# Pre-norm attention with an int8 feed-forward on one core: layer norm two batches ahead, softmax sums moved ahead of stack loads, other places for the side blocks

## Chip, core and metric

One core of a Trainium2 chip. The metric is the device time of one launch in microseconds, the median of several runs. In the profile TensorE's granted clock stands as a share of 2.4 GHz: 1.00 is 2.4 GHz, 0.50 is 1.2 GHz.

## What is computed

```python
x = L0_attn_x                                   # (8, 1024, 256), float32
x = x + attention(layernorm(x), Wq, Wk, Wv, Wo) # 16 heads of 16, RoPE, causal softmax
x = x + ffn(layernorm(x), rhs)                  # rows and rhs (256 x 256) quantised to int8
# attention: score = q k^T, masked, softmax(score / sqrt(16)), times v, times Wo^T
# ffn: round(lhs / lhs_scale) @ round(rhs / rhs_scale), times both scales;
#      lhs_scale = max|row| / 127, rhs_scale = max|column| / 127
```

## The kernel before

The kernel is written engine by engine, with hand-made semaphores. It goes through 8 batches of 1024 rows. A batch is `run(body)`, and it has 4 groups of 4 heads; a group has 12 steps (`COMBOS`: a half of the queries against a block of 128 keys, only the causal part). So a batch has 48 steps, and a step number t below means group t // 12, step t % 12 of it.

**The main work of a step.** TensorE makes the scores of the next step for 4 heads (`key_scores`, L541, in a ring of 3 PSUM banks), ScalarE takes exp of them (`exps`, L706), GpSimd zeroes the upper triangle of a block on the diagonal (`mask_diagonal`, L1135), and TensorE multiplies the step before with the values (`values`, L559, which waits for exps and mask). The softmax's maximum is found beforehand: TensorE makes bf16 scores with queries on the partitions (`max_scores`, L577, "fills", ring of 3 banks), VectorE reduces each fill (`take_max`, L841). `FILLS_AT` says how many fills a step of the group has: 4, 3, 3, 2, 4, 3, 4, 3, 4, 2, 5, 2; from step 7 of a group on they belong to the group after next. When a group's maxima are complete, they are negated, transposed through TensorE (side block "mx"), copied to `max_rows` by ScalarE and put by a DMA from ScalarE's queue into two extra rows of that group's `stack_q` (L746). The first scores of the group wait for it (`max_rows_placed`).

**Queries and keys** are split in three bf16 parts each and stacked (96 rows) so that one matmul gives an exact product. The parts go to HBM and come back as stacks: `store_parts` (L380), then `load_stack` (L399): six DMAs of 128 to 384 KB, 1.5 MB in all, per group.

**The side work.** Everything but attention itself is cut into small blocks that stand at steps given by hand in tables. `SIDE` places the blocks of TensorE, all through one PSUM bank: of the next batch "xt" (transposes of the normed x), "qk" (projections of q and k) and "v"; of the batch before "wo" (output projection), "tq" (transposed int8 rows) and "ff" (feed-forward). ScalarE empties xt, qk, v and mx after the exps of the step that follows; VectorE empties the others. `VECTOR_SIDE` places VectorE's part by step and by the number of the fill after which it stands: "stats", "aggr", "shift" (layer norm of x), "sums" (reciprocal of the softmax sums, L888), "scale" (attn times reciprocal), "add" (residual), "row_stats", "row_aggr", "shift_rows" (second layer norm), "amax" and "row_scale" (L932 to L941), "quantT", "finish". `SCALAR_SIDE` places "norm" (L752), "rows" (L762), "scaled" (L769, which waits for the inverse of row_scale) and "quant" on ScalarE, `POOL_SIDE` and `ROPE_AT` the powers (rstd), the joins and the 28 rope operations per half of the heads (L1110) on GpSimd. A piece of rope has 7 operations, and the first waits for the swapped pairs (`swap_pairs`, L373).

**SyncE's queue** is a list written out in `run(body)` (L437): each entry waits for its semaphores, then issues. `move_out` (L410, L412) takes a group's raw output and its sums off `o_raw`; `spread_recips` waits for the reciprocal, stores it to HBM and reads it back spread over partitions (L418, L425). All wait in line: an entry that waits holds up those behind it.

A body has flags: `tail` (there is a batch before), `ahead` (there is a batch after). Batch 0 is `FIRST`, batch 7 is `LAST`. Ahead of batch 0 a prologue norms batch 0, projects it, ropes it and takes the first maxima; behind batch 7 an epilogue finishes it.

## Time and profile before

| | |
|---|---|
| median of 3 runs | 1491.71 us (1486.98 to 1499.35) |
| profiled execution, its own time | 1491.35 us |
| its span, first to last instruction | 1489.6 us |
| granted TensorE clock, mean | 0.938 |
| TensorE, VectorE, ScalarE, GpSimd busy | 85%, 66%, 60%, 54% of the span |
| prologue, batch 0, batches 1 to 6, batch 7, epilogue | 114.2, 150.2, 170.4 to 172.4 each, 141.6, 56.7 us |
| DMA | 139.67 MB, mean 94 GB/s |

Times in the rows are microseconds from the span's start. PE is TensorE's matmuls, PEld its weight loads, DVE VectorE, ACT ScalarE, POOL GpSimd, SP SyncE; a q behind a name is that engine's own queue (issue of DMAs and waits). A batch is taken to begin with its first exp, and "steps 5 to 8" is the time from the first exp of step 5 to the first exp of step 8 on ScalarE. TensorE works one step ahead of ScalarE in scores, so its block of step t falls into the stretch of step t + 1.

### The profile page before, as it was taken

The numbers are of one execution on the slowest core, as the hardware profiler recorded it, in microseconds if no ns is written. First come the engines' busy times: TensorE is split into PE (matmuls) and PEld (weight loads), VectorE is DVE, ScalarE is ACT, GpSimd is POOL, SyncE is SP. The second block draws the span as 40 slices with busy tenths as digits, with TensorE's granted clock in tenths as the row PEclk, the third lists the DMA queues.
The fourth block names the chain that finished last, engine by engine and source line by source line (L and its number), as shares of the span: only waits on it lengthen the run. The fifth ranks groups of instructions, "written<-read, shape, count | busy, mean of one in ns | idle before, by whom it ended". The sixth has DMA issues, their size and how long they took to land.

```text
span 1489.6 us, 23300 instructions
## 1 busy us (share of the span) xinstructions
PE 1265.1 (85%) x8032; PEld 544.5 (37%) x8064; DVE 977.9 (66%) x1951; ACT 889.0 (60%) x1985; POOL 798.3 (54%) x822
## 2 busy tenths in 40 slices
PE   4478989798997989798997989988997989979844
PEld 2223334243442434243342434333442434424212
DVE  4087656668775686767776777767676677757514
ACT  2107656566775576565766666655765666746743
POOL 3782758247661858338581668528681476611212
PEclk9759999899998999999999999999998999989986
DMA  4355162812754164711736145621727127440130
GB/s 134 88 113 97 51 135 70 175 33 61 150 121 97 51 117 110 168 30 55 158 96 138 50 82 135 144 65 47 151 72 175 33 62 151 95 93 1 49 69 29
DMA packets 82404, 139.67 MB, mean 94 GB/s; under 512 B 11120, under 2 KB 63600, under 8 KB 76144
## 3 DMA queue, kind: packets, MB, share of 16 engines
q1 hardware_dynamic: 79216, 137.66, 40.5%
q8 instruction: 65, 1.06, 0.3%
q10 hardware_dynamic: 3072, 0.53, 0.2%
q14 instruction: 51, 0.42, 0.1%
HBM read 77.86 MB, written 34.08 MB: 75 GB/s over the span
## 4 chain that ended last, share of the span: by engine, by line
PE 45%; DVE 15%; ACT 13%; DMA 12%; POOL 7%; SPq 4%; issue 3%; ACTq 1%; POOLq 0%; DVEq 0%
PE o_bank L559 11%; PE scores L541 10%; DVE maxima L841 8%; PE max_bank L577 8%; DMA sums<-o_raw 7%; ACT probs L706 7%; PE side_bank L596 5%; PE side_bank L611 4%; SPq L399 4%; POOL parts L1110 3%; PE side_bank L601 3%; DMA k_scratch<-parts 2%; DMA stack_k<-k_scratch 2%; PE max_bank L574 2%; ACT xn L769 2%
## 5 line engine op out<-in xcount | busy, mean ns | idle before, releaser
L841 DVE TENSOR_REDUCE maxima<-max_bank 128x1 f32<-128x512 f32 (+4 forms) x1248 | 757.6, 642 | 353.6 <-PE max_bank L577 345.9
L706 ACT ACTIVATE probs<-scores 128x512 f32<-128x512 f32 (+3 forms) x1536 | 694.4, 495 | 366.0 <-PE scores L541 345.3
L541 PE MATMUL scores<-stack_q,stack_k 98*128 98x512 bf16 (+3 forms) x1536 | 502.2, 334 | 36.2 <-ACT probs L706 31.0
L577 PE MATMUL max_bank<-stack_k,stack_q 96*128 96x512 bf16 (+3 forms) x1536 | 464.0, 339 | 19.9 <-DVE maxima L841 16.2
L1135 POOL TENSOR_SCALAR_AFFINE_SELECT probs<-probs 128x512 f32<-128x512 f32 x256 | 163.4, 638 | 529.5 <-ACT probs L706 529.2
L559 PE MATMUL o_bank<-probs,v_unit 128*32 128x512 f32 (+3 forms) x3072 | 335.8, 510 | 6.3 <-ACT o_raw L716 4.1
L541 PEld LDWEIGHTS scores<-stack_q,stack_k 98*128 98x128 bf16 x1536 | 148.6, 98 | 338.3 <-ACT probs L706 228.0
L574 PE MATMUL max_bank<-mask,ident_b 128*128 128x128 bf16 (+1 forms) x704 | 171.0, 243 | 80.5 <-DVE maxima L841 66.3
L577 PEld LDWEIGHTS max_bank<-stack_k,stack_q 96*128 96x128 bf16 x1536 | 151.4, 100 | 157.7 <-DVE maxima L841 79.3
L574 PEld LDWEIGHTS max_bank<-mask,ident_b 128*128 128x128 bf16 x736 | 73.0, 99 | 150.1 <-DVE maxima L841 109.7
L559 PEld LDWEIGHTS o_bank<-probs,v_unit 128*32 128x32 f32 x3072 | 61.1, 108 | 132.9 <-ACT probs L706 67.2
L611 PE MATMUL side_bank<-wo,attn 128*128 128x256 f32 x256 | 73.0, 414 | 19.6 <-DVE attn L892 17.2
L1110 POOL TENSOR_TENSOR raw_q<-raw_q,cos_t 128x512 f32<-128x512 f32 x32 | 40.6, 1269 | 76.9 <-DMA swapped<-raw_q 69.3
L1110 POOL TENSOR_TENSOR swapped<-swapped,sin_t 128x512 f32<-128x512 f32 x64 | 81.3, 1271 | 0.0
L596 PE MATMUL side_bank<-xnT,wk 128*128 128x512 f32 x128 | 68.1, 619 | 14.2 <-ACT raw_k L731 12.8
L1110 POOL TENSOR_TENSOR parts<-rotated,parts 128x512 bf16<-128x512 f32 x64 | 74.1, 1158 | 0.0
L752 ACT ACTIVATE xt<-xt,shift,rstd 128x256 f32<-128x256 f32 x64 | 38.2, 607 | 58.0 <-DVE shift L882 57.8
L596 PE MATMUL side_bank<-xnT,wq 128*128 128x512 f32 x128 | 66.6, 607 | 2.7 <-ACT raw_q L731 1.4
L601 PE MATMUL side_bank<-wv,xnT 128*128 128x256 f32 x256 | 66.2, 383 | 2.7 <-ACT v_all L737 2.1
L611 PEld LDWEIGHTS side_bank<-wo,attn 128*128 128x128 f32 x256 | 51.6, 207 | 33.1 <-DVE attn L892 17.5
L888 DVE RECIPROCAL sums<-sums 64x128 f32<-64x128 f32 x16 | 15.1, 941 | 71.9 <-DMA sums<-o_raw 71.9
L762 ACT ACTIVATE xn<-res,shift,rstd 128x256 f32<-128x256 f32 x64 | 38.7, 610 | 28.7 <-DVE shift L925 28.5
(75 smaller groups left out, 1112.4 us busy)
## 6 DMA issues: line engine op xcount, KB each, us to landing
q_scratch<-parts SPq DMA_DIRECT2D x32, 384.0 KB, 2.6
k_scratch<-parts SPq DMA_DIRECT2D x32, 384.0 KB, 2.5
stack_q<-q_scratch SPq DMA_DIRECT2D x32, 384.0 KB, 6.3
stack_k<-k_scratch SPq DMA_DIRECT2D x32, 384.0 KB, 8.8
xt<-x SPq DMA_DIRECT2D x8, 1024.0 KB, 6.6
swapped<-raw_q SPq DMA_DIRECT2D x64, 128.0 KB, 3.6
swapped<-raw_k SPq DMA_DIRECT2D x64, 128.0 KB, 2.8
stack_q<-q_scratch SPq DMA_DIRECT2D x32, 256.0 KB, 6.8
```

Source lines behind the costliest of these rows:

```text
L399: sp.dma_start(stack[z][g][row:row + DK * times, :, :], src).then_inc(stack_loaded[g], 16)
L541: nc.tensor.matmul(scores[step % RING][:, 0:w], stack[1][g][0:STACK + 2, i, P * kb:P * (kb + 1)], stack[0][g][0:STACK + 2, i, q0:q0 + w], ...
L559: last = nc.tensor.matmul(o_bank[32 * i:32 * (i + 1), q0 - BANK * c:q0 - BANK * c + w], v_unit[g % 2][:, kb, i, :], probs[ci % PROB_TILES] ...
L574: nc.tensor.matmul(bank[:, :, kw - P:kw], ident_b[:, :], mask[:, 0:heads, :], start=True, stop=False, skip_group_check=True)
L577: last = nc.tensor.matmul(bank[:, i, :], stack[0][g][0:STACK, h0 + i, P * qb:P * (qb + 1)], stack[1][g][0:STACK, h0 + i, k0:k0 + kw], star ...
L596: last = nc.tensor.matmul(side_bank[:, :], (wq, wk)[z][:, k, P * h:P * (h + 1)], xnT[:, k, BANK * c:BANK * (c + 1)], start=(k == 0), stop= ...
L601: last = nc.tensor.matmul(half[:, s, :], xnT[:, k, P * (2 * n + s):P * (2 * n + s + 1)], wv[:, k, :], start=(k == 0), stop=(k == KH - 1))
L611: last = nc.tensor.matmul(half[:, s, :], attn[:, k, P * (2 * n + s):P * (2 * n + s + 1)], wo[:, k, :], start=(k == 0), stop=(k == KH - 1))
L706: nc.scalar.activation(probs[ci % PROB_TILES][:, i, 0:w], scores[step % RING][:, 0:w], ACT.Exp, scale=float(DK) ** -0.5).then_inc(exp_done, 1)
L841: nc.vector.tensor_reduce(maxima[:, part, qb, h0:h0 + heads], bank, AX.X, ALU.max)\
L1110: nc.gpsimd.tensor_tensor(*args).then_inc(rope_step, 1)
L1135: nc.gpsimd.affine_select(out=block_, in_=block_, compare_op=ALU.is_ge, fill=zero, base=0, pattern=[[0, GH], [1, P]], channel_multiplier=-1)\
```

## The change

- The norm of x runs two batches ahead: a new flag `second` (there is a batch b + 2) takes the place of `ahead` for stats, aggr, shift, power and norm; `load_x(b + 2)` stands behind the last xt block of the body; batch 1 is normed in the prologue. The xt blocks of the next batch move to steps 0 to 3.
- In SyncE's list only `load_stack(b, 2)` is left ahead of `move_out(b - 1, 3)`; the load of x and of stack 3 come later, stack 3 right behind `spread_recips(b - 1, 1)`. `load_stack(b + 1, 0)` comes ahead of `move_out(b, 0)`, and loads and swaps are in other places among each other.
- The tables are new: qk, wo and v blocks stand at steps 4, 8 and 10 of a group and step 0 or 2 (4 or 5 fills mostly), tq and ff between them; VectorE's side work is moved to fit; rope of the first half begins at step 6 instead of 14.
- A side block is issued whole, behind the fourth score matmul of the step, instead of in two halves behind the third and the fourth.
- The `sem_inc(passed, 1)` instructions between waits are gone.

```diff
 SIDE = {
-    7: ("mx", 0), 8: ("xt", 0), 9: ("xt", 1), 10: ("xt", 2), 11: ("xt", 3),
...
+    0: ("xt", 0), 1: ("xt", 1), 2: ("xt", 2), 3: ("xt", 3), 4: ("qk", 0), 7: ("mx", 0), 8: ("qk", 1),
+    10: ("qk", 2), 12: ("qk", 3), 16: ("wo", 0), 19: ("mx", 0), 20: ("wo", 1), 22: ("wo", 2), 24: ("wo", 3),
...
 VECTOR_SIDE = {
...
-    22: [(0, "shift_rows", 1), (1, "row_stats", 4), (2, "row_stats", 5), (3, "amax", 0), (4, "row_scale", 0)],
...
+    22: [(3, "add", 2)], 23: [(0, "amax", 0), (1, "row_scale", 0)],
...
 SCALAR_SIDE = {
-    7: [(1, "norm", 0), (2, "norm", 1)], 8: [(1, "norm", 2), (2, "norm", 3)], 9: [(1, "norm", 4), (2, "norm", 5)],
-    10: [(1, "norm", 6), (2, "norm", 7)],
+    44: [(1, "norm", 0), (2, "norm", 1)], 45: [(1, "norm", 2), (2, "norm", 3)], 46: [(1, "norm", 4), (2, "norm", 5)],
+    47: [(1, "norm", 6), (2, "norm", 7)],
 }
...
-ROPE_AT = {(0, 1): [0, 0, 2, 2, 2, 3, 2, 3, 2, 3, 2, 3], (0, 2): [2, 2] + [0] * (NC - 2),
-           (1, 2): [0] * 6 + [2, 2, 2, 1, 2, 1], (1, 3): [2, 2, 2, 1, 2, 2, 2, 1, 2, 1, 1, 0]}
+ROPE_AT = {(0, 0): [0] * 6 + [2, 2, 2, 1, 2, 2], (0, 1): [2, 1, 2, 2, 2, 1, 2, 2, 1, 1, 1, 0],
+           (1, 2): [0] * 6 + [2, 2, 2, 1, 2, 2], (1, 3): [2, 1, 2, 2, 2, 1, 2, 2, 1, 1, 1, 0]}
...
+        self.second = b + 2 < B
...
             def run(body):
                 b = body.b
-                if body.ahead and body.tail:
-
-                    load_x(b + 1)
                 if body.tail:
                     load_stack(b, 2)
-                    load_stack(b, 3)
                     move_out(b - 1, 3)
-                    load_residual(b - 1)
-                    spread_recips(b - 1, 1)
                 if body.ahead:
                     swap_pairs(b + 1, 0, 0, 0, body.emptied("qk", 0))
+                if body.tail:
+                    spread_recips(b - 1, 1)
+                    load_stack(b, 3)
+                if body.ahead:
                     swap_pairs(b + 1, 0, 0, 1, body.emptied("qk", 1))
                     store_parts(b + 1, 0, 0, 0)
                     swap_pairs(b + 1, 0, 1, 0, body.emptied("qk", 2))
+                if body.tail:
+                    load_residual(b - 1)
+                if body.second:
+                    sp.wait_ge(side_ready, body.used("xt", 3) + 1)
+                    load_x(b + 2)
...
                     store_parts(b + 1, 0, 1, 1)
                     load_stack(b + 1, 0)
+                move_out(b, 0, body if body.tail else None)
                 move_out(b, 1)
...
-                            if i >= GH - 2:
+                            if i == GH - 1:
                                 for kind, n in body.side(g, ci):
                                     element = b + 1 if kind in OF_NEXT else b - 1
-                                    if (i == GH - 1) == (kind == "mx"):
-                                        side_wait(kind, n, element, GROUPS * b + g + 1)
-                                    side(kind, n, body.use(g, kind, n), [i - GH + 2])
+                                    side_wait(kind, n, element, GROUPS * b + g + 1)
+                                    side(kind, n, body.use(g, kind, n))
...
             empty("mx", 0, len(PROLOGUE), 0, 0)
+            for s in range(SB):
+                normalise(1, s)
             run(FIRST)
```

SyncE's list at the head of batch 1, before (names as in the code; `res` is the residual, `rec_scratch` the reciprocals in HBM; the six rows of a stack load are cut to their first and last):

```order
L359 DMA xt<-x 128x8x256
L399 DMA stack_q<-q_scratch 48x1x4096
...
L399 DMA stack_k<-k_scratch 16x4096
L399 DMA stack_q<-q_scratch 48x1x4096
...
L399 DMA stack_k<-k_scratch 16x4096
L410 DMA attn<-o_raw 64x1024
L412 DMA sums<-o_raw 32x1x128
L431 DMA res<-x 128x8x256
L418 DMA rec_scratch<-sums 64x128
L425 DMA recips<-rec_scratch 128x1x1024
```

and in the changed kernel, whose line numbers are some lines lower:

```order
L392 DMA stack_q<-q_scratch 48x1x4096
...
L392 DMA stack_k<-k_scratch 16x4096
L402 DMA attn<-o_raw 64x1024
L404 DMA sums<-o_raw 32x1x128
L368 DMA swapped<-raw_q 64x512 x2
L410 DMA rec_scratch<-sums 64x128
L415 DMA recips<-rec_scratch 128x1x1024
L392 DMA stack_q<-q_scratch 48x1x4096
...
L392 DMA stack_k<-k_scratch 16x4096
L368 DMA swapped<-raw_q 64x512 x2
```

x and one stack have gone from ahead of the sums, and the second stack now stands between the spread of the reciprocals and the second swap of pairs.

VectorE in batch 1 around step 22, which has five fills (`TENSOR_REDUCE maxima` is a fill's maximum), before:

```order
L841 TENSOR_REDUCE maxima<-max_bank 128x1
L925 SCALAR_TENSOR_TENSOR shift<-mean_var,rstd 128x2
L841 TENSOR_REDUCE maxima<-max_bank 128x1
L908 BN_STATS stats<-res 128x6
L841 TENSOR_REDUCE maxima<-max_bank 128x1
L908 BN_STATS stats<-res 128x6
L841 TENSOR_REDUCE maxima<-max_bank 128x1
L932 TENSOR_REDUCE row_amax<-xn 128x2
L841 TENSOR_REDUCE maxima<-max_bank 128x1
L938 TENSOR_SCALAR row_scale<-row_amax 128x2
L941 RECIPROCAL row_inv<-row_scale 128x2
L841 TENSOR_REDUCE maxima<-max_bank 128x1
```

and in the changed kernel, steps 22 and 23 and the first fill of 24:

```order
L835 TENSOR_REDUCE maxima<-max_bank 128x1 x4
L895 TENSOR_TENSOR res<-side_bank,res 128x512
L835 TENSOR_REDUCE maxima<-max_bank 128x1 x2
L924 TENSOR_REDUCE row_amax<-xn 128x2
L835 TENSOR_REDUCE maxima<-max_bank 128x1
L930 TENSOR_SCALAR row_scale<-row_amax 128x2
L933 RECIPROCAL row_inv<-row_scale 128x2
L835 TENSOR_REDUCE maxima<-max_bank 128x4
```

Row_amax and row_scale stand one step later, in the step with two fills, and shift and statistics are no longer among the five.

## Rows read from the trace of the kernel before

**Rows 1.** The page, busy time by engine.
```profile
PE 1265.1 (85%) x8032; PEld 544.5 (37%) x8064; DVE 977.9 (66%) x1951; ACT 889.0 (60%) x1985; POOL 798.3 (54%) x822
```
**Rows 2.** Chain of waits in batch 5: start, us, what.
```profile
958.75 13.06 DMA sums<-o_raw
...
994.87 0.86 PE side_bank L596 x2
```
**Rows 3.** Timeline of SyncE's queue, head of batch 5: start, us, instruction.
```profile
947.81 0.49 SPq L359 DMA_DIRECT2D xt<-x  x1
950.47 1.85 SPq L399 DMA_DIRECT2D stack_q<-q_scratch  x3
...
972.88 0.49 SPq L418 DMA_DIRECT2D rec_scratch<-sums  x1
974.77 0.64 SPq L425 DMA_DIRECT2D recips<-rec_scratch  x1
```
**Rows 4.** Timeline of VectorE at step 5 of batch 5.
```profile
963.70 1.75 DVE L841 TENSOR_REDUCE maxima<-max_bank 128x1 f32<-128x384 f32 x3
971.91 0.94 DVE L888 RECIPROCAL sums<-sums 64x128 f32<-64x128 f32 x1 [6.46 <-DMA sums<-o_raw]
```
**Rows 5.** Busy time by stretch, steps 5 to 8: batches 0, 5, 7, all eight.
```profile
core 0: us, PE busy (x) PEld busy (x) DVE busy (x) ACT busy (x) POOL busy (x), PEclk, DMA share, GB/s
125.20:134.70 9.50, 8.40 (x58) 2.77 (x56) 8.98 (x28) 7.52 (x17) 2.33 (x2) 1.00 1.01 173
...
960.30:978.10 17.80, 10.47 (x56) 2.96 (x55) 10.47 (x31) 7.45 (x16) 2.93 (x3) 0.81 0.81 184
...
1302.40:1323.00 20.60, 9.94 (x58) 3.21 (x56) 7.99 (x15) 6.61 (x15) 1.27 (x2) 0.75 0.88 160
sum 144.00, PE 82.09 PEld 23.82 DVE 80.22 ACT 59.20 POOL 21.16; mean PE 10.26 PEld 2.98 DVE 10.03 ACT 7.40 POOL 2.65
```
**Rows 6.** The same, steps 20 to 26: batches 0 and 5, all eight.
```profile
174.10:189.10 15.00, 14.63 (x113) 5.84 (x112) 11.15 (x22) 10.39 (x26) 14.77 (x15) 1.00 0.23 70
...
1020.90:1047.00 26.10, 21.09 (x130) 9.49 (x129) 19.28 (x40) 14.02 (x32) 21.53 (x22) 0.93 0.13 42
...
sum 187.70, PE 156.27 PEld 68.89 DVE 141.06 ACT 108.28 POOL 141.87; mean PE 19.53 PEld 8.61 DVE 17.63 ACT 13.54 POOL 17.73
```
**Rows 7.** Timeline of VectorE at step 22 of batch 5.
```profile
1036.57 0.67 DVE L932 TENSOR_REDUCE row_amax<-xn 128x2 f32<-128x512 f32 x1
...
1037.76 0.85 DVE L938 TENSOR_SCALAR row_scale<-row_amax 128x2 f32<-128x2 f32 x1
```
**Rows 8.** Timeline of ScalarE at step 24 of batch 5.
```profile
1038.85 0.60 ACT L769 ACTIVATE xn<-xn,magic,row_inv 128x256 f32<-128x256 f32 x1 [2.75 <-DVE row_inv L941]
```
**Rows 9.** Busy time: steps 26 to 36 of batch 0, 8 to 12 and all of batch 5.
```profile
189.10:227.70 38.60, 34.49 (x199) 13.08 (x198) 20.74 (x38) 21.35 (x48) 23.49 (x25) 0.91 0.71 138
...
978.10:991.10 13.00, 11.69 (x92) 5.58 (x91) 7.63 (x14) 10.58 (x26) 1.27 (x2) 1.00 0.09 23
...
949.20:1119.60 170.40, 154.21 (x1005) 67.58 (x1008) 121.65 (x243) 110.66 (x248) 99.44 (x101) 0.97 0.43 101
```
**Rows 10.** The page, DMA issues of max_rows: count, KB, median us to landing.
```profile
stack_q<-max_rows ACTq DMA_DIRECT2D x64, 8.0 KB, 1.9
```
**Rows 11.** The max_rows transfers issued at 1070.0 and 1070.6, under stack 1's load.
```profile
DMA to landing us min/median/max: 6.9/7.2/7.4
```
**Rows 12.** DMA issues, a stack load's last piece: alone (1050:1060), queued (1062:1069).
```profile
stack_k<-k_scratch SPq DMA_DIRECT2D x1, 128.0 KB, 8.9
...
stack_k<-k_scratch SPq DMA_DIRECT2D x1, 128.0 KB, 10.0
```
**Rows 13.** Chain of waits in the epilogue: the spread of the reciprocals.
```profile
1442.22 8.32 DMA recips<-rec_scratch
```
**Rows 14.** Timeline of ScalarE at the end of the prologue.
```profile
110.97 1.24 ACTq L746 DMA_DIRECT2D stack_q<-max_rows  x2
114.23 2.45 ACT L706 ACTIVATE probs<-scores 128x512 f32<-128x512 f32 x5 [3.28 <-PE scores L541]
```
**Rows 15.** Groups by line: one rope operation on GpSimd.
```profile
L1110 POOL TENSOR_TENSOR raw_q<-raw_q,cos_t 128x512 f32<-128x512 f32 x32 | 40.6, 1269 | 76.9 <-DMA swapped<-raw_q 69.3 <-ACT probs L706 7.6
```

90 lines of the change are left out of this document (40 added, 50 removed), and 7 rows, old and new, of the table SIDE.

## The prediction

> **What bounds the kernel now.** I read the page first: TensorE is busy 85% of the span [rows 1]; no other engine is near that, so what can be won is TensorE's idle time and the time it runs at its lower clock. Then the chain of waits of one middle batch, and the timelines of SyncE's queue and VectorE at the place where the chain leaves TensorE. The chain sits 13.06 us on the transfer of the softmax sums [rows 2]. The queue shows why: before the sums it has issued the next x (1 MB) and two stack loads of 1.5 MB each [rows 3], and they land in order. VectorE finishes its maxima at 965.45 and waits 6.46 us for the sums [rows 4]; the max banks fill and TensorE stops.
>
> Then I cut each batch by the exp steps (48 per batch) and asked for the busy time of the stretches. "Steps 5 to 8" takes 9.50 us in the first batch, which has no sums to wait for, 17.80 us in batch 5 and 20.60 us in the last, with TensorE granted 0.81 and 0.75 of its clock [rows 5]. The second hole is steps 20 to 26: 15.00 us for 14.63 busy in batch 0, 26.10 us for 21.09 busy in batch 5 [rows 6]. There VectorE runs row_amax and row_scale of the row norm among the five maxima of one step [rows 7], and ScalarE waits 2.75 us for the inverse with the next exps queued behind it [rows 8]. Elsewhere little is idle: 1.3 us of 13.0 in steps 8 to 12 [rows 9].
>
> **The change, part by part.** The sum is made against the profiled execution's own 1491.35 us (span 1489.6 and 1.75 around it); the median of the three runs is 1491.71, so the same scale.
>
> (a) Sums ahead of loads. Only the load of stack 2 is left ahead of the sums. Its first piece is issued at 950.47, three pieces per 1.85 us [rows 3]; the last of the six, some 3.2 us on, lands 8.9 us after its issue, as such a piece does with nothing before it [rows 12]: 962.5. The sums land about 2 us later, 964.5. VectorE gets there at 965.45 today [rows 4], and later after the change, because the four xt blocks and qk 0 now stand in steps 0 to 4. So the wait goes whole, and what is late next is TensorE itself. All eight stretches sum to 144.00 us [rows 5]; at 9.50 each they would be 76.0: **-68.0**. This holds the wait and the slow clock behind it, because batch 0 has neither. In the last batch nothing is put ahead of the wait, and I leave 1 us of it: **+1**.
>
> (b) The row chain spread out. Row_amax and row_scale leave the step with five maxima for one with two, and statistics move likewise. In steps 20 to 26 the stretches sum to 187.70 us with 156.27 busy; less batch 0's 0.37 idle, 31.1 us are idle [rows 6]. In four batches the busy time is also about 1.65 us above the 19.3 to 19.4 us of the others at full clock (21.09 for batch 5, [rows 6]), 6.6 in all. Ends: 0 and -37.7. The dependence (row_amax, row_scale, inverse, ScalarE) stays as long as it was and only its neighbours thin out, so I take two thirds: **-25**.
>
> (c) Batch 0, steps 26 to 36: 38.60 us for 34.49 busy at clock 0.91 [rows 9]. There stack loads stood before the swaps of pairs in the queue, and these are now apart. Ends 0 and -5.8; I take **-4**.
>
> (d) Norm two batches ahead. Eight norms of batch 1 go into the prologue, behind the first max_rows and before the first exp. ScalarE's DMA issue ends there at 112.21, the first exp starts at 114.23 [rows 14]; eight activations at the 0.49 us of an exp there (2.45 for five) are 3.9, of which 2.0 fit the gap: **+2**. Ends 0 and +4. The statistics and GpSimd's power of that batch lie beside the 37 maxima or the rope and cost nothing. Inside a batch the norms move from steps 7 to 10 to steps 44 to 47, where TensorE has as little work beside four exps and two norms: 1.3 us idle there [rows 9] becomes about 1.3 here, no gain, no loss. Batch 6 has no norm at all any more: **-1.5**.
>
> (e) Whole side blocks. Same matmuls; the pair of qk takes 0.86 us per half [rows 2] in one piece or two. With three score banks ScalarE runs dry earlier within such a step, but a step with a heavy block is TensorE's anyway: I take 0. The ends: outside its two holes batch 5 is idle for 170.40 - 154.21 - 7.33 - 5.01 = 3.9 us [rows 5, 6, 9], and if halves caused an eighth of that, -3 over six batches; one half of 0.86 us exposed per batch would be +5.
>
> (f) What the load of stack 3 now collides with. It moves behind the reciprocal and its spreading. Count from R, the reciprocal in step 5: its store is issued at R + 1.0, the spread at R + 2.9 (971.91, 972.88, 974.77 in [rows 3, 4]), the first piece of stack 3 at R + 3.5. Without queueing the last piece lands 12.1 us on, R + 15.6; behind a spread that takes 8.32 us [rows 13] and with the 10.0 us of a queued piece [rows 12] it is R + 21.2. Into that time falls the max_rows transfer of step 7. Usually it lands in 1.9 us [rows 10]; issued under a stack load it took 6.9 to 7.4 [rows 11], that is until the load was over. The Trainium skill (DMA: Bandwidth & Descriptors, section "Queues, rings and completion order") says that a DMA engine takes turns between queues packet by packet; by that rule the small transfer from ScalarE's queue would slip through in some 2 us and term (f) would be 0, the sum 10.5 lower. The trace does not agree here, and I go by the rows. TensorE needs max_rows when step 11 opens, at R + 17.8: steps 5 to 12 took 9.50 + 13.00 us [rows 5, 9], less the 4.7 before R and the 3.2 of xt blocks gone, plus two qk blocks of 1.73. Landing at R + 16.6 to 22.2 costs 0 to 4.4 us per batch; I take 1, nearer the low end, since the spread covers only part of the queues' work: 6 x 1 = **+6**. The last batch has no qk blocks, so it needs them at R + 14.3: 2.3 to 7.9, I take **+4.5**.
>
> (g) Rope earlier. Swap qk 1 is queued behind that same stack 3, so GpSimd's eighth rope operation starts about 5 us late. Behind it stand the diagonal masks for which TensorE's value matmuls wait, and steps 13 to 15 carry no side block now, so GpSimd (two ropes of 1.27 us [rows 15] and a mask per step) has little time to catch up. By my count mask 13 is 1 us late. Ends 0 and 3 per batch; I take 1: **+6**.
>
> Sum: 1491.35 - 68.0 + 1 - 25 - 4 + 2 - 1.5 + 6 + 4.5 + 6 = 1412.35, say **1412**. The sem_inc instructions taken out are worth nothing here: they stood behind waits.
>
> **Rivals.** A, everything pays and nothing new waits: -68 - 37.7 - 5.8 + 2 - 1.5 gives 1380. For it: the new order is spaced evenly, and a max_rows transfer that finds no load in its way lands in 1.9 us [rows 10]. Against: the transfers of (f) do overlap by count. (The skill's rule above would put (f) at 0 and so speaks for A.)
> B, only the sums pay: the row chain waits at its new place as at the old, (b) is 0, so 1437. For it: GpSimd's rstd, ScalarE's exps and VectorE still hand over three times per pair of rows, and the inverse keeps its distance of two steps from ScalarE's use.
> C, the change does not do what it says: the sums stay late because VectorE waits instead on the spread or TensorE on max_rows for just as long. Then (a) is lost, 1412 + 68 = 1480, within 1%. Against it: the sums' landing and VectorE's arrival are apart by some 5 us after the change.
> D, slower: stack 3 is late by its own length. Place: TensorE at step 11 waiting for max_rows, then for masks. Price: 13.2 us of a stack load in flight (3.2 us of issue and 10.0 for the last piece [rows 3, 12]), 2.1 us for busy time at the low clock (10.47 against 8.40 in [rows 5]), and 4 for GpSimd's three late ropes: 19.3 x 7 = 135, less the 16.5 already in (f) and (g): 1412 + 119 = 1531. It makes the kernel slower by over 1% from a delay of some 16 us per batch on: 79 us of gain and 15 us of that 1%, by 7, on top of the 2.4 already in. Against: the longest path I can build ends 4.4 us after R + 17.8.
>
> **How the numbers follow.** Forecast 0.50 (own range 1395 to 1430), A 0.24, B 0.18, C 0.04, D 0.04. The range goes from A to a little over B, 1380 to 1440, and leaves out C, D and part of A. About 1% is what a measurement of this kernel tells from no change; faster by over that holds the forecast, A and B: 0.92; within it C: 0.04; slower D: 0.04.
>
> **What would show it.** Right: VectorE's reciprocal of step 5 no longer waits for the sums; steps 5 to 8 take about 9.5 us plus qk 0's 1.7, at full clock; a middle batch takes 157 to 160 us instead of 170.4 [rows 9]. Right for (b): ScalarE's wait for row_inv falls under 1 us and steps 20 to 26 show about 2 us idle. For (f): max_rows of step 7 takes 6 to 12 us to land and TensorE's first scores of the next group wait about 1 us for it, more in the last batch. For (g): value matmuls that wait for GpSimd around steps 13 to 15. Wrong: a wait of over 5 us per batch on any of max_rows, swapped or rstd, or a batch that still takes over 165 us.

## The result, and the profile after

| | before | after |
|---|---|---|
| median | 1495.53 us (1486.98 to 1500.36) | 1373.57 us (1371.27 to 1375.26) |
| ratio to before | | 0.9189, 95% interval 0.9139 to 0.9239 |
| span of the profiled execution, mean clock | 1489.6 us, 0.938 | 1373.5 us, 0.959 |
| prologue, batch 0, batches 1 to 6, batch 7 | 114.2, 150.2, 170.4 to 172.4, 141.6 us | 117.4, 142.1, 152.6 to 157.6, 131.7 us |

The kernel got 8.1% faster. The forecast of 1412 and its range, 1380 to 1440, were both too slow: the direction was right, the size 38 us short.

The page after, busy time by engine, and TensorE's granted clock in 40 slices (tenths). Against [rows 1] TensorE is busy 38 us less in the same number of matmuls, and its clock is at 9 in every slice from the fifth to the last two, which hold the end of batch 7 and the epilogue.

```profile
PE 1227.5 (89%) x8032; PEld 547.3 (40%) x8064; DVE 994.9 (72%) x1951; ACT 874.9 (64%) x1985; POOL 796.1 (58%) x822
PEclk9857999999999999999999999999999999999976
```

SyncE's queue at the head of batch 5 after (start, us, instruction), which answers to [rows 3]: the last three of the six pieces of stack 2, the sums, a swap, the reciprocals, and only then stack 3 (its first three pieces).

```profile
879.38 1.81 SPq L392 DMA_DIRECT2D stack_k<-k_scratch  x3
886.48 0.52 SPq L402 DMA_DIRECT2D attn<-o_raw  x1
887.04 0.59 SPq L404 DMA_DIRECT2D sums<-o_raw  x1
896.53 1.14 SPq L368 DMA_DIRECT2D swapped<-raw_q  x2
898.59 0.47 SPq L410 DMA_DIRECT2D rec_scratch<-sums  x1
900.43 0.65 SPq L415 DMA_DIRECT2D recips<-rec_scratch  x1
901.54 1.85 SPq L392 DMA_DIRECT2D stack_q<-q_scratch  x3
```

VectorE at step 5 there, against [rows 4]: the 6.46 us in brackets are gone.

```profile
897.02 0.69 DVE L835 TENSOR_REDUCE maxima<-max_bank 128x1 f32<-128x512 f32 x1 [0.20 <-PE max_bank L570]
897.63 0.94 DVE L881 RECIPROCAL sums<-sums 64x128 f32<-64x128 f32 x1
```

Busy time by stretch after: steps 5 to 8 of batches 0, 5 and 7 and the sum of all eight (columns as in [rows 5]). 144.00 us became 77.30, at full clock; a projection block of q is now in seven of them. The windows shown for the changed kernel begin 0.8 to 0.9 us ahead of the exps that they are named for (those of the experiments up to 0.5 us); their lengths are right, and with exact starts TensorE's busy time in the sums below differs by at most 0.4 us.

```profile
129.60:139.50 9.90, 9.54 (x66) 3.73 (x65) 5.86 (x10) 7.97 (x17) 0.79 (x2) 1.00 0.77 139
...
892.00:901.90 9.90, 9.54 (x66) 3.70 (x62) 6.68 (x12) 7.92 (x17) 2.37 (x3) 1.00 0.15 34
...
1196.10:1204.30 8.20, 7.84 (x62) 2.98 (x61) 6.86 (x13) 7.33 (x15) 0.84 (x2) 1.00 0.04 6
sum 77.30, PE 74.46 PEld 28.95 DVE 52.57 ACT 62.85 POOL 17.52; mean PE 9.31 PEld 3.62 DVE 6.57 ACT 7.86 POOL 2.19
```

The same, steps 20 to 26, batch 5 and all eight, against [rows 6]: 187.70 became 158.10, the idle part 31.4 became 4.2.

```profile
939.40:959.80 20.40, 19.87 (x136) 10.30 (x129) 17.79 (x38) 12.20 (x29) 11.71 (x13) 1.00 0.46 99
...
sum 158.10, PE 153.93 PEld 77.89 DVE 133.13 ACT 95.38 POOL 81.42; mean PE 19.24 PEld 9.74 DVE 16.64 ACT 11.92 POOL 10.18
```

The same, steps 26 to 36 of batch 0 and the whole of batch 5, against [rows 9].

```profile
189.10:219.20 30.10, 29.50 (x202) 11.74 (x201) 21.88 (x39) 20.15 (x48) 15.97 (x18) 1.00 0.73 127
879.40:1032.40 153.00, 148.01 (x1012) 67.47 (x1008) 122.98 (x243) 108.75 (x249) 99.08 (x101) 1.00 0.50 112
```

ScalarE at step 25 after, against [rows 8]: 2.75 us of wait for the inverse became 0.18.

```profile
957.48 0.60 ACT L761 ACTIVATE xn<-xn,magic,row_inv 128x256 f32<-128x256 f32 x1 [0.18 <-DVE row_inv L933]
```

TensorE now has the waits of the terms (f) and (g); over the whole run (us, times, longest):

```profile
PE scores L534 <- DMA stack_q<-max_rows: 10.7, 7, 3.5
...
PE o_bank L552 <- POOL probs L1129: 3.1, 5, 0.6
```

One of the seven waits for max_rows, of 2.9 us, lies in the prologue and was there before. The six in the batches are 0.2 to 1.9 us in batches 1 to 5 and 3.5 us in the last, 7.8 us in all. The five for GpSimd's mask are 0.6 us each, in step 15.

And the two max_rows transfers of step 7 of batch 5 took, as forecast,

```profile
DMA to landing us min/median/max: 9.8/10.3/10.8
```

Cutting each batch at its exps as in the prediction and adding up the eight batches shows where the time went, for the kernels that the argument needs (us, worked out from the starts of the exps, so it differs from the rows by their rounding; the last batch ends with the start of its last exp):

| steps | before | after | e9 | e10 | e11 | e5 | e12 |
|---|---|---|---|---|---|---|---|
| 0 to 5 | 88.6 | 99.6 | 88.6 | 89.6 | 100.0 | 100.5 | 100.0 |
| 5 to 8 | 143.9 | 77.1 | 72.2 | 65.1 | 77.2 | 77.1 | 77.1 |
| 8 to 12 | 102.1 | 115.9 | 89.7 | 90.1 | 107.1 | 106.9 | 103.8 |
| 12 to 20 | 228.5 | 188.2 | 228.5 | 216.2 | 190.2 | 177.6 | 177.6 |
| 20 to 26 | 187.6 | 158.1 | 184.9 | 158.6 | 169.0 | 158.4 | 158.0 |
| 26 to 36 | 273.7 | 255.3 | 281.8 | 290.4 | 273.1 | 255.3 | 250.2 |
| 36 to 44 | 213.6 | 194.2 | 214.6 | 198.0 | 217.8 | 194.1 | 195.5 |
| 44 to 48 | 80.6 | 111.8 | 87.2 | 108.0 | 87.2 | 111.7 | 108.3 |

### The profile page after: what moved, and what is told of

Its sections match the earlier page's. It is cut to its first block, busy times and chain, and to the rows that moved or that the text cites. A ratio compares the mean times of both kernels' runs of the same rounds, so it can differ in the third digit from the quotient of the medians.

```text
span 1373.5 us, 22802 instructions
## 1 busy us (share of the span) xinstructions
PE 1227.5 (89%) x8032; PEld 547.3 (40%) x8064; DVE 994.9 (72%) x1951; ACT 874.9 (64%) x1985; POOL 796.1 (58%) x822
## 4 chain that ended last, share of the span: by engine, by line
PE 59%; ACT 12%; DVE 11%; DMA 7%; POOL 6%; issue 2%; ACTq 1%; SPq 0%; POOLq 0%; DVEq 0%
PE o_bank L552 16%; PE scores L534 14%; PE max_bank L570 12%; ACT probs L698 7%; DVE maxima L835 7%; PE side_bank L589 5%; PE side_bank L604 4%; PE side_bank L594 4%; DMA swapped<-raw_q 3%; PE max_bank L567 2%; POOL parts L1107 2%; DMA stack_q<-max_rows 2%; POOL raw_q L1107 1%; ACT xt L744 1%; POOL swapped L1107 1%
## 5 line engine op out<-in xcount | busy, mean ns | idle before, releaser
L835 DVE TENSOR_REDUCE maxima<-max_bank 128x1 f32<-128x512 f32 (+4 forms) x1248 | 749.2, 640 | 293.8 <-PE max_bank L570 290.0
L698 ACT ACTIVATE probs<-scores 128x512 f32<-128x512 f32 (+3 forms) x1536 | 676.1, 496 | 273.7 <-PE scores L534 263.7
L534 PE MATMUL scores<-stack_q,stack_k 98*128 98x512 bf16 (+3 forms) x1536 | 490.1, 332 | 32.9 <-ACT probs L698 20.9
L570 PE MATMUL max_bank<-stack_k,stack_q 96*128 96x512 bf16 (+3 forms) x1536 | 456.9, 335 | 6.1 <-DVE maxima L835 3.4
L552 PE MATMUL o_bank<-probs,v_unit 128*32 128x512 f32 (+3 forms) x3072 | 328.6, 500 | 12.6 <-ACT o_raw L708 6.4
L1107 POOL TENSOR_TENSOR swapped<-swapped,sin_t 128x512 f32<-128x512 f32 x64 | 87.3, 1364 | 0.0
L604 PE MATMUL side_bank<-wo,attn 128*128 128x256 f32 x256 | 65.1, 399 | 19.3 <-DVE attn L885 17.0
L589 PE MATMUL side_bank<-xnT,wk 128*128 128x512 f32 x128 | 63.1, 616 | 14.6 <-ACT raw_k L723 13.2
L723 ACT ACTIVATE raw_k<-side_bank 128x512 f32<-128x512 f32 x32 | 19.1, 598 | 52.6 <-PE side_bank L589 32.6
L594 PEld LDWEIGHTS side_bank<-wv,xnT 128*128 128x128 f32 x256 | 46.7, 190 | 12.1 <-ACT v_all L729 3.3
```

The costliest lines, as they stand in the source:

```text
L534: nc.tensor.matmul(scores[step % RING][:, 0:w], stack[1][g][0:STACK + 2, i, P * kb:P * (kb + 1)], stack[0][g][0:STACK + 2, i, q0:q0 + w], ...
L552: last = nc.tensor.matmul(o_bank[32 * i:32 * (i + 1), q0 - BANK * c:q0 - BANK * c + w], v_unit[g % 2][:, kb, i, :], probs[ci % PROB_TILES] ...
L570: last = nc.tensor.matmul(bank[:, i, :], stack[0][g][0:STACK, h0 + i, P * qb:P * (qb + 1)], stack[1][g][0:STACK, h0 + i, k0:k0 + kw], star ...
L589: last = nc.tensor.matmul(side_bank[:, :], (wq, wk)[z][:, k, P * h:P * (h + 1)], xnT[:, k, BANK * c:BANK * (c + 1)], start=(k == 0), stop= ...
L594: last = nc.tensor.matmul(half[:, s, :], xnT[:, k, P * (2 * n + s):P * (2 * n + s + 1)], wv[:, k, :], start=(k == 0), stop=(k == KH - 1))
L604: last = nc.tensor.matmul(half[:, s, :], attn[:, k, P * (2 * n + s):P * (2 * n + s + 1)], wo[:, k, :], start=(k == 0), stop=(k == KH - 1))
```

## Experiments

Each result is the median with its range; ratios are to runs of the kernel before on the same chip (medians of before 1492.4 to 1494.6).

### The loads and the sums

**e1_sums**: the kernel before, SyncE's list alone.

```diff
-                if body.ahead and body.tail:
-                    load_x(b + 1)
                 if body.tail:
                     load_stack(b, 2)
-                    load_stack(b, 3)
                     move_out(b - 1, 3)
-                    load_residual(b - 1)
                     spread_recips(b - 1, 1)
+                    load_stack(b, 3)
+                    load_residual(b - 1)
...
                     store_parts(b + 1, 0, 1, 1)
+                    if b + 2 < B:
+                        sp.wait_ge(side_ready, body.used("xt", 3) + 1)
+                        load_x(b + 2)
```

> The kernel before with the loads alone moved: x is loaded in the batch before, and stack 3 behind the spread of the reciprocals; tables, blocks and norm stay. Theory (the wait for the sums and the slow clock behind it are worth 68 us, and the rest of the gain comes from the tables and the whole blocks): steps 5 to 8 fall to about 9.5 us in every batch, time about 1430, of which 5 to 8 us are given back in the last batch for max_rows. Rival 1 (nearly the whole 118 us of gain is this wait): 1380 to 1390. Rival 2 (the wait moves on to max_rows or the swaps of pairs): above 1460.

1458.24 us (1453.48 to 1459.41), ratio 0.9758 (0.9727 to 0.9789). Steps 5 to 8 fell to 75.8 us in all, but steps 8 to 12 grew from 102.1 to 120.9. The waits of TensorE name the cause (2.9 of the 20.4 us are the prologue's, as before):

```profile
PE scores L541 <- DMA stack_q<-max_rows: 20.4, 8, 4.1
```

**e8_sums_rows**: e1_sums, and stack 3 is held until the max_rows of step 7 are there.

```diff
                     spread_recips(b - 1, 1)
+                    sp.wait_ge(max_rows_placed, 32 * (GROUPS * b + 2))
                     load_stack(b, 3)
```

> This is the kernel before with the two loads moved (as in e1_sums) and the load of stack 3 held until the max_rows of step 7 have landed. Theory 1, the max_rows transfer under stack 3 is what e1_sums gave back: steps 8 to 12 fall from 14.9 to 16.3 us to the 13.0 of before (10.4 in the last batch), TensorE's wait of 20.4 us for max_rows goes, and the kernel takes 1425 to 1438 us against e1_sums' 1458. Rival, the sums' wait has moved to something else than max_rows (the slow clock behind it, late swaps of pairs): it stays within 8 us of e1_sums, 1450 to 1460.

1430.94 us (1428.64 to 1432.33), ratio 0.9583 (0.9557 to 0.9610): 27 us under e1_sums, as theory 1 has it. Steps 8 to 12 of the middle batches are back at 13.0 us; for batch 5, e1_sums first, then e8_sums_rows:

```profile
948.80:965.10 16.30, 12.17 (x96) 5.79 (x93) 9.32 (x18) 11.04 (x28) 1.90 (x3) 0.96 0.97 169
```

```profile
939.90:952.90 13.00, 11.70 (x93) 5.66 (x92) 8.38 (x18) 10.71 (x27) 1.91 (x3) 1.00 0.62 122
```

So the order of the loads is worth 62 us with max_rows kept free, and 36 without.

**e5_rows_first**: the changed kernel with the same hold, behind the second swap.

```diff
                     spread_recips(b - 1, 1)
-                    load_stack(b, 3)
                 if body.ahead:
                     swap_pairs(b + 1, 0, 0, 1, body.emptied("qk", 1))
+                if body.tail:
+                    sp.wait_ge(max_rows_placed, 32 * (GROUPS * b + 2))
+                    load_stack(b, 3)
```

> The changed kernel with the load of stack 3 held back until max_rows of step 7 has landed and the second swap of pairs has been issued. Theory (f and g of the prediction: max_rows queued behind stack 3 costs about 1 us in a middle batch and 5.5 us with the slow clock in the last, the late rope another 0.6): max_rows of step 7 lands in 1.9 us, TensorE no longer waits for it, time 1358 to 1364. Rival (stack 3 and what is queued behind it are now late for the third swap and the residual, which costs as much): 1374 or more.

1356.82 us (1354.19 to 1360.37), ratio 0.9086 (0.9057 to 0.9115): 16.8 us under the changed kernel. The transfers of step 7 of batch 5 now land in

```profile
DMA to landing us min/median/max: 2.4/2.4/2.5
```

**e4_loads_first**: the changed kernel with the load of stack 3 back.

```diff
                     load_stack(b, 2)
+                    load_stack(b, 3)
                     move_out(b - 1, 3)
...
                     spread_recips(b - 1, 1)
-                    load_stack(b, 3)
```

> This is the changed kernel with one entry back in its old place: the load of stack 3 stands ahead of the softmax sums again, so 3 MB of loads are ahead of them (x stays behind). Theory 1, the wait for the sums comes back for the rest of the load and nothing takes it up: 6 to 8 us of wait for sums on VectorE in steps 5 to 8 of every batch with a batch before it, the slow clock behind it, less the 17 us that e5_rows_first showed for max_rows, so 1410 to 1435 us. Rival, the blocks that now stand in steps 0 to 4 and the norm's statistics having left VectorE give the sums time to arrive: under 3 us of wait, and 1375 to 1395 us.

1384.99 us (1383.46 to 1387.13), ratio 0.9281 (0.9243 to 0.9319): 11.4 us slower, the time of the rival, by the mechanism of theory 1 at about half its size. VectorE waits 41.0 us for sums where it waited 15.1 (the epilogue's alone), so 3.7 us in each of seven batches, and steps 5 to 8 sum to 106.40 us; max_rows then land freely and give the 17 us of e5_rows_first back.

```profile
DVE sums L881 <- DMA sums<-o_raw: 41.0, 8, 15.1
```

### Whole blocks or halves

**e2_whole**: the kernel before with whole side blocks. **e3_split**: the changed kernel with halves. **e7_both**: e5_rows_first with halves. **e12_whole_last**: e7_both, but whole blocks in the last batch. The line that decides, halves above and whole below:

```diff
-                            if i >= GH - 2:
+                            if i == GH - 1:
```

> The kernel before with side blocks issued whole behind the fourth score matmul, nothing else. Theory (four matmuls in a row keep TensorE busy for about 1.6 us where two halves take 2 x 0.86, some 2 us per batch): 1475 to 1480. Rival (issuing whole is worth nothing, and the lower busy time of the changed kernel comes from the new places): 1490, within 0.3% of before.

1494.42 us, ratio 0.9991 (0.9967 to 1.0014): nothing for the kernel. Within a batch time moves all the same: in its profile steps 20 to 26 sum to 176.7 us against 187.6, and steps 26 to 36 to 282.2 against 273.7.

> The changed kernel with its side blocks in two halves again, behind the third and the fourth score matmul. Theory (whole blocks save some 2 us per batch): 1386 to 1392 against 1374. Rival (halves cost nothing): 1374.

1368.85 us (1364.93 to 1370.36), ratio 0.9157 (0.9124 to 0.9189): 4.7 us under the changed kernel.

> This is e5_rows_first (the changed kernel with the load of stack 3 held until the max_rows of step 7 have landed, 1356.8 us) with the side blocks issued in two halves again as in e3_split. Theory 1, both gains stand apart and add: 4 to 5 us under e5_rows_first, about 1352. Rival, halves only helped where TensorE waited behind a late load: no difference from e5_rows_first within 2 us.

1350.53 us (1348.02 to 1350.81), ratio 0.9043 (0.9018 to 0.9068): 6.3 us under e5_rows_first. Halves pay where the tables are new, and add to the other gain.

> This is e7_both (halves, 1350.5 us) with the side blocks of the last batch issued whole. In the profiles the last batch took 127.0 us whole (e5_rows_first, steps 36 to 44 19.3 us) and 129.4 in halves (e7_both, steps 36 to 44 21.5 us at a lower clock). Theory 1, the way of issuing in the last batch decides that: 1 to 3 us faster than e7_both. Rival, the lower clock there comes by chance: no difference within 1.5 us.

1346.80 us (1345.39 to 1350.45), ratio 0.9028 (0.8990 to 0.9066): 3.7 us under e7_both by the medians, with ranges that overlap, so this last gain is not certain. It is the lowest median here, 27 us under the changed kernel.

### The tables, in a square

**e9_norm_two**: e8_sums_rows with the norm two batches ahead; steps 0 to 47 of `SIDE` stay as before.

> This is e8_sums_rows with the norm of x two batches ahead (statistics, aggregates, shift, power and norms in steps 36 to 47, batch 1 normed in the prologue); the transposes, projections and the row chain stay in their old places. Theory 1, the norm's places don't matter to TensorE: within 4 us of e8_sums_rows. Rival, the eight statistics in steps 2 and 3 held the maxima up, and the norms in steps 7 to 10 the exps: 1 to 1.5 us a batch in steps 0 to 12, so 8 to 12 us faster than e8_sums_rows.

1430.01 us (1423.21 to 1434.93), ratio 0.9575 (0.9537 to 0.9614): no difference from 1430.94. Its profiled execution, with a span of 1421.4, lies below that median; in it steps 0 to 12 are 19 us shorter than in e8_sums_rows, more than the rival's 8 to 12, and steps 44 to 48 and the prologue 9 longer. How much is left, between 0 and 9 us, the runs don't tell.

**e10_late_half**: e9_norm_two with the new tables for steps 16 to 47. **e11_early_half**: e5_rows_first with the old tables for steps 13 to 47.

```diff
 SIDE = {
+    12: ("qk", 0), 13: ("qk", 1), 14: ("qk", 2), 15: ("qk", 3), 16: ("wo", 0), 19: ("mx", 0), 20: ("wo", 1),
```

```diff
 SIDE = {
+    10: ("qk", 2), 12: ("qk", 3), 15: ("wo", 0), 18: ("wo", 1), 19: ("mx", 0), 21: ("wo", 2), 24: ("wo", 3),
```

> This is e9_norm_two with the new tables for steps 16 to 47 (row chain, output projection, feed-forward, second half of q and k, values, rope of the second half); steps 0 to 15 keep the old places, but for the last block of the first half of q and k, which goes from step 16 to 15. Theory 1, the row chain spread out is what the tables give: steps 20 to 26 lose 30 to 34 us over the eight batches and the kernel is 35 to 45 us faster than e9_norm_two. Rival 1, the forecast's size: 25 us. Rival 2, the gain of steps 20 to 26 comes from the q and k blocks having left steps 12 to 15 for steps 4 to 12, which isn't done here: under 15 us.

1392.13 us (1381.39 to 1392.19), ratio 0.9301 (0.9254 to 0.9348).

> This is e5_rows_first (1356.8 us) with the tables of steps 13 to 47 of the kernel before; transposes, the first half of q and k and its rope keep their new early places (steps 0 to 12, rope from step 6). With e9_norm_two (neither half new, 1430.0), e10_late_half (late half new, 1392.1) and e5_rows_first (both) it makes a square. Theory 1, the early half pays for one thing, stack 0 of the next batch landing in time for the fills of step 31, for which TensorE waits 27.2 us in e10_late_half but only some 20 in e9_norm_two (10 of each in the prologue's or the first batch's load): 8 to 18 us under e9_norm_two, 1412 to 1422. Rival 1, the two halves add: 35 us under e9_norm_two, about 1395. Rival 2, the early half pays nothing alone: 1430.

1394.42 us (1392.70 to 1397.40), ratio 0.9345 (0.9307 to 0.9384).

| | late half old | late half new |
|---|---|---|
| early half old | e9: 1430.0 | e10: 1392.1 |
| early half new | e11: 1394.4 | e5: 1356.8 |

The halves add: 36 and 35 us for the early one, 38 and 38 for the late one. My theory for e11, 8 to 18 us by stack 0 alone, fell; rival 1 had the number. Two edits ride along with the early half: the new order of SyncE's list at the head of a batch, and whole blocks (e9 and e10 issue halves, e11 and e5 whole blocks). With halves the corner where both are new is e7_both, 1350.5, and the early half is then worth 42 us beside the new late one; its other corner was not run with halves.

The early half takes 16 us out of steps 20 to 26 (184.9 to 169.0), where none of its blocks stands. Not all of it need be the tables, since e2_whole alone took 11 us out of that stretch and gave 8.5 back in the next.

**e13_early_old_rope** and **e14_best_old_rope**: e11_early_half and e12_whole_last with the rope of the first half in its old steps (shown for the first half alone).

```diff
-ROPE_AT = {(0, 0): [0] * 6 + [2, 2, 2, 1, 2, 2], (0, 1): [2, 1, 2, 2, 2, 1, 2, 2, 1, 1, 1, 0],
+ROPE_AT = {(0, 1): [0, 0, 2, 2, 2, 3, 2, 3, 2, 3, 2, 3], (0, 2): [2, 2] + [0] * (NC - 2),
...
+                move_out(b, 0, body if body.tail else None)
+                if body.ahead:
                     store_parts(b + 1, 0, 1, 1)
                     load_stack(b + 1, 0)
-                move_out(b, 0, body if body.tail else None)
```

> This is e11_early_half (1394.4 us) with the rope of the first half back in its old steps, 14 to 25 instead of 6 to 23, and the raw output of group 0 moved out ahead of the last store of parts as in the kernel before; all blocks of TensorE stay where they are in e11_early_half. Theory 1, the rope beside the row chain was the cost of steps 20 to 26: that stretch goes back from 169 to about 185 us over the eight batches, steps 26 to 36 gain some us more from the late stack 0, and the kernel takes 1410 to 1420 us. Rival, TensorE's blocks made it (the projections out of steps 12 to 16): within 6 us of e11_early_half.

1507.60 us, ratio 1.0076 (1.0047 to 1.0105).

> This is e12_whole_last (all new tables, stack 3 behind max_rows, 1346.8 us) with the same edit as e13_early_old_rope: the rope of the first half in steps 14 to 25. Theory 1, the rope's place is worth as much as in e10_late_half, where it was old too: TensorE waits again for stack 0 in steps 31 to 33 (27 us in e10_late_half), steps 26 to 36 grow from 250 to 275 to 290 us, and the kernel takes 1370 to 1390 us. Rival, what cost time in e10_late_half was the projections' place, and the rope alone is made up for: under 8 us slower.

1435.99 us, ratio 0.9603 (0.9560 to 0.9645). Both missed everything expected, since the edit did more than it said. In the new list the residual's load stands behind a store of parts, and the store waits for that rope. VectorE's add waited for it (e14; 90.3 us in e13):

```profile
DVE res L900 <- DMA res<-x: 62.6, 6, 11.1
```

**e16_rope_res** and **e17_early_rope_res** are these two with `load_residual(b - 1)` right behind the load of stack 3.

```diff
                     load_stack(b, 3)
+                    load_residual(b - 1)
...
-                if body.tail:
-                    load_residual(b - 1)
```

> This is e14_best_old_rope with the load of the residual behind the load of stack 3, so that no store of parts stands ahead of it; against e12_whole_last (1346.8 us) only the rope of the first half (steps 14 to 25) and two places in SyncE's list differ. Theory 1, the rope's place acts through stack 0 of the next batch alone: steps 12 to 20 go back to 177 to 182 us, steps 20 to 26 stay at 158 to 160, steps 26 to 36 stay at about 265 against 250, and the kernel takes 1358 to 1372 us. Rival, VectorE's small operations beside the rope cost too: steps 20 to 26 take over 165 us and the kernel over 1375.

1385.44 us (1379.40 to 1387.31), ratio 0.9267 (0.9230 to 0.9305): 39 us slower than e12_whole_last, 13 to 27 more than theory 1 had. Steps 12 to 20 are back at 177.6; steps 20 to 26 take 162.0, between theory 1 and the rival; steps 26 to 36 take 281.7 instead of 250.2. TensorE's waits for stack 0 account for 12 of these 31 us:

```profile
PE max_bank L570 <- DMA stack_k<-k_scratch: 22.5, 8, 10.2
```

(e12_whole_last: 10.4, once, in the prologue.) What holds the rest of that stretch was not taken apart.

> This is e13_early_old_rope with the load of the residual behind the load of stack 3; against e11_early_half (1394.4 us) only the rope of the first half and two places in SyncE's list differ. Theory 1, beside the old row chain the late rope makes the inverse later: steps 20 to 26 take 178 to 186 us against 169 (e9_norm_two: 184.9) and the kernel 1410 to 1422 us. Rival, the projections' old places made that difference: steps 20 to 26 stay within 3 us of 169, and what is lost lies in steps 26 to 36, 3 to 10 us.

1418.57 us (1416.08 to 1422.49), ratio 0.9498 (0.9463 to 0.9534): 24 us slower than e11_early_half, and steps 20 to 26 take 178.8 us against 169.0, as theory 1 has it. The sums of that stretch, e11_early_half and then e17_early_rope_res: GpSimd's work comes back into it and VectorE needs 6.9 us more for the same instructions. Another 11 us of the 24 lie in steps 26 to 36 (273.1 to 284.4).

```profile
sum 169.00, PE 152.01 PEld 68.27 DVE 125.49 ACT 106.83 POOL 58.81; mean PE 19.00 PEld 8.53 DVE 15.69 ACT 13.35 POOL 7.35
```

```profile
sum 178.70, PE 153.38 PEld 69.94 DVE 132.35 ACT 106.85 POOL 152.68; mean PE 19.17 PEld 8.74 DVE 16.54 ACT 13.36 POOL 19.08
```

The traces show how the rope reaches ScalarE's wait for the inverse. In batch 2, with row_scale of the first pair at its old place (the last slot of step 22) or at its new one (the second of step 23), and the rope of the first half late or early:

| | before | e17 | e11 | e10 | e16 | after |
|---|---|---|---|---|---|---|
| row_scale's slot, rope | old, late | old, late | old, early | new, late | new, late | new, early |
| row_scale lasts, ns | 853 | 631 | 159 | 1294 | 1241 | 319 |
| ScalarE's wait, us | 2.75 | 2.47 | 1.83 | 1.17 | 1.12 | 0.19 |

At either slot the wait grows with row_scale, by the same amount or up to 0.2 us more. The kernel before has the same step within itself: in batches 1 to 5 row_scale lasts 851 to 923 ns and ScalarE waits 2.75 to 2.82 us, in batch 6 it lasts 160 ns and the wait is 1.83. So of the 2.6 us by which the wait fell, about 0.9 is the rope's and about 1.6 goes with the new late tables, slot and neighbours together.

### The row chain

**e6_amax_early**: the changed kernel with row_amax and row_scale of the first pair back among five fills.

```diff
-    22: [(3, "add", 2)], 23: [(0, "amax", 0), (1, "row_scale", 0)],
+    22: [(3, "add", 2), (3, "amax", 0), (4, "row_scale", 0)],
```

> This is the changed kernel (1373.6 us) with row_amax and row_scale of the first pair of rows back in step 22, among five fills; all else of the row chain stays spread out. Theory 1, the crowded step was the cost in steps 20 to 26: 1 to 2 us in each of seven batches, 8 to 14 us slower. Rival 1, the neighbours that left (statistics and shift) made the room: no difference within 4 us. Rival 2, earlier is better, since the inverse reaches ScalarE sooner: 3 to 8 us faster.

1379.67 us (1377.39 to 1381.34), ratio 0.9244 (0.9199 to 0.9289). The kernel is 6 us slower, but steps 20 to 26 sum to 158.2 us against 158.1: to stand among five fills was not the cost, as rival 1 has it. Whether the statistics and the shift that left that step made the room is not shown, since they stayed away. Where the 6 us are is open.

**e15_scaled_early**: e12_whole_last with ScalarE's scaled and quant one step earlier, so one step behind the inverse.

```diff
-    SCALAR_SIDE[25 + 4 * j_] = [(0, "scaled", 2 * j_), (1, "scaled", 2 * j_ + 1), (2, "quant", j_)]
+    SCALAR_SIDE[24 + 4 * j_] = [(0, "scaled", 2 * j_), (1, "scaled", 2 * j_ + 1), (2, "quant", j_)]
```

> This is e12_whole_last (1346.8 us) with ScalarE's scaled and quant one step earlier (24, 28, 32, 36 instead of 25, 29, 33, 37), so one step behind the inverse of the first pair instead of two. Theory 1, ScalarE then waits for the inverse as before the change (2.7 us in each batch at step 24) and the exps behind it wait too: steps 20 to 26 grow by 1 to 2.5 us a batch and the kernel is 8 to 18 us slower. Rival, the wait is taken up by the three score banks and TensorE's fills: within 3 us.

1478.91 us (1476.10 to 1480.63), ratio 0.9885 (0.9843 to 0.9927): 132 us slower, where I expected 8 to 18. ScalarE's wait, and steps 26 to 36 of batch 2 and all eight:

```profile
ACT xn L765 <- DVE row_inv L937: 71.4, 31, 3.0
```

```profile
510.60:553.80 43.20, 37.34 (x218) 14.61 (x212) 28.37 (x60) 25.45 (x58) 18.61 (x21) 0.84 0.39 78
...
sum 323.10, PE 277.60 PEld 108.42 DVE 211.50 ACT 196.91 POOL 134.12; mean PE 34.70 PEld 13.55 DVE 26.44 ACT 24.61 POOL 16.77
```

The same stretches of e12_whole_last:

```profile
488.00:520.20 32.20, 31.48 (x215) 12.96 (x212) 28.20 (x60) 25.10 (x58) 18.52 (x21) 1.00 0.61 111
...
sum 250.20, PE 241.49 PEld 97.85 DVE 210.72 ACT 193.39 POOL 137.77; mean PE 30.19 PEld 12.23 DVE 26.34 ACT 24.17 POOL 17.22
```

A wait of 2.1 to 3.0 us (once 1.1) with exps behind it now stands at steps 24, 28, 32 and 36 of seven batches, 27 times in all; the other four of the line are the epilogue's. That makes 4.9 us each (4.7 over the 28 places). In this stretch 36.1 of the 72.9 us more are busy time, at a clock that fell to 0.84 in batch 2, and 36.8 are idle. My expectation missed twice: I priced only the wait at step 24, and at 1 to 2.5 us a batch, where steps 20 to 26 grew from 158.0 to 190.5, 4.6 us a batch.

**e18_scaled_late**: the kernel before with that one wait taken out.

```diff
+del SCALAR_SIDE[24]
+SCALAR_SIDE[25] = [(0, "scaled", 0), (1, "scaled", 1), (1, "quant", 0), (2, "rows", 2), (2, "rows", 3)]
-24: ("wo", 3), 25: ("tq", 0), 27: ("qk", 4)
+24: ("wo", 3), 26: ("tq", 0), 27: ("qk", 4)
```

> This is the kernel before with ScalarE's scaled and quant of the first pair of rows one step later (25 instead of 24), and the transposes and the copy that follow them one step later too (26); all else is the kernel before. Theory 1, the wait of 2.75 us for the inverse, once a batch with exps queued behind it, is the whole second hole, at the 4.7 us a wait that e15_scaled_early showed (132 us for 28 waits): 25 to 33 us faster than before, steps 20 to 26 from 187.7 to about 160. Rival 1, the forecast's view that neighbours thinned out made it: under 8 us. Rival 2, the five activations in one step take part of it back: 10 to 20 us.

1483.90 us (1480.58 to 1491.66), ratio 0.9941 (0.9906 to 0.9975). Step 24 of batch 2 takes 3.3 us instead of 6.4, and steps 20 to 26 fall from 187.6 to 169.6, but steps 26 to 36, which got the transposes and the heavy step 25's rest, grow by 8.5. So 8.5 us are left, between the rivals, and theory 1 fell. Taking the wait out gives 18 of the 30 us of the second hole. The stretch comes to 158.6 us only with the new late tables (e10_late_half), where a wait of 1.2 us is still there; which of their moves gives the other 12 us, and keeps the 18, was not taken apart.

## Why the prediction was too slow

- **The step that failed: the cap on what the new tables could give.** I read off the idle time of two holes, took -25 for the second, (b), and put nothing for the tables elsewhere, because "elsewhere little is idle". The tables, with the order of SyncE's list and the whole blocks that go with them, gave 73 us (e9 to e5; 80 with halves, e9 to e7), where (b), (c), (e) and (g) together say 23. In the profiled executions of e9 and e5 the batches shrank by 65.7 us, of which 38.2 were idle time and 27.5 busy time of TensorE, so busy time was no floor. Batch 1, both at a granted clock of 1.00, has the same 1006 matmuls in 2.1 us less of busy time; first e9_norm_two, then e5_rows_first:

```profile
267.10:427.50 160.40, 149.84 (x1006) 66.62 (x1008) 122.22 (x243) 110.78 (x248) 99.22 (x101) 1.00 0.46 107
```

```profile
260.20:412.60 152.40, 147.74 (x1006) 67.50 (x1009) 123.02 (x243) 108.72 (x248) 98.43 (x102) 1.00 0.50 114
```

- **(b), -25: near in size, its reason not borne out.** Steps 20 to 26 lost 29.5 us. I wrote that the dependence stays as long as it was and only its neighbours thin out. But to stand among five fills cost nothing in that stretch (e6_amax_early), and the dependence did get shorter: ScalarE's wait fell from 2.75 to 0.19 us, by the new late tables and by the rope, while the distance of two steps between the inverse and its use stayed. A wait of this kind costs more than its length, 4.9 us (e15_scaled_early). Thinner neighbours may have done part of it; no run shows that.
- **(a), -67: right.** The stretch lost 66.7 us in the rows above, with some 12 us of projection blocks moved into it, and e8_sums_rows lost 65.5 in it and 62 in all. Its measure, batch 0's 9.50 us, was itself not free: it held the statistics of x. With these gone it is 8.1 us (e10_late_half).
- **The rope's place, priced only as a cost in (g), is the largest part that a run took out by itself**: 24 us in half-new tables (e17) and 39 in the full ones (e16), each with the two places of SyncE's list that go with it. It acts at two places: the row chain of steps 20 to 26 (10 us in e17, 4 in e16) and steps 26 to 36 (11 and 31 us), where the wait for the stack of the next batch is 12 of the 31.
- **(g), +6: too high.** Over the whole run TensorE's value matmuls waited 3.1 us for GpSimd, 0.6 at step 15 of five batches.
- **(c), -4:** that stretch of batch 0 lost 8.5 us, of which 1.7 is a projection block that left it (twice 0.86, [rows 2]), so 6.8, just beyond the end that I gave.
- **(d), +2 and -1.5: right within its ends.** The prologue took 3.2 us more. Steps 44 to 48 of batch 6, without norms, take 13.7 us against 15.1.
- **(e), 0: a little off.** Whole blocks cost 4.7 to 6.3 us in the new tables, about the upper end that I had named, and nothing in the old ones.
- **(f), +10.5: the mechanism right, the size low.** It is 16.8 us. The last batch has 6.1 of it (forecast 4.5; steps 8 to 20, the changed kernel against e5_rows_first), the others 10.7 (forecast 6), though TensorE's waits by name are only 4.3 us there. The terms given for the moment at which TensorE needs the rows add up to R + 18.1, not 17.8, which changes no term.
- Of the rivals, A had the size nearest (1380), but not its reason: max_rows did wait, and it was the tables that paid more. B and D fell. C described a shift to max_rows that is there, at 17 us instead of 68.
- Of what the profile was to show: steps 5 to 8 took 9.9 us (about 11.2 forecast), a middle batch 152.6 to 157.6 (157 to 160), ScalarE's wait for the inverse 0.18 (under 1), max_rows of step 7 about 10 us (6 to 12), TensorE's wait for it 0.2 to 1.9 us in five batches and 3.5 in the last (1 each, more in the last). Three marks pointed past the forecast: steps 5 to 8, the middle batches, and steps 20 to 26, 0.5 us idle each instead of 2.

By the runs the 119 us from before to the changed kernel are 62 for the sums with max_rows kept free (e8), 1 for the norm (e9), 73 for the tables with the order of the list and the whole blocks (e5), less 17 for max_rows held up in the changed kernel. How the 73 split among single moves is open but for the rope's place.

## What to carry to other kernels

A profile's idle time did not bound what a new schedule gave here: TensorE's busy time can shrink too, here by 27.5 us of 1168 from e9 to e5, so bound a table change by the best comparable stretch in the trace. Count the distance between a producer and its use in slots within a step, not in steps, where a queue of urgent work stands behind the user, and look at what runs on the neighbouring engine in that slot. And before a small, urgent transfer is due, keep large loads off the queues: holding a load by one semaphore was worth 17 to 27 us.
